# First attention's stage: gate and up products as 64-row halves of TensorE's array, with score pairs singly between them

### What does this kernel compute?

```python
xn = _layernorm(x)                       # x: (2, 512, 512)
# first attention, per head, after the rotary embedding
scores = einsum('bhsd,bhtd->bhst', xq, keys) * scale
scores = where(causal, scores, -inf)
out = einsum('bhst,bhtd->bhsd', softmax(scores), values)
# first feed-forward: every weight is w * (su @ sv), su and sv of rank 4
a = xn @ (gate_w * (gate_su @ gate_sv)).T
b = xn @ (up_w * (up_su @ up_sv)).T
d = silu(a) * b
x = x + out @ w_o + d @ (down_w * (down_su @ down_sv)).T
```

### What does the change do?

Between steps 4 and 212 each 128-row product becomes two 64-row products, one on rows 0 to 63 and one on rows 64 to 127, issued in turn. The low half is one job (12 products into one bank) ahead of the high half, and the second half to come to a job adds to the bank that the first has begun. Products get a third bank, and the ring of the key scores and values has two instead of three. The bursts are dissolved: ten of twelve steps hold one pair of score products, in which the maxima's side has been arranged to 512 columns throughout. The transposes of the maxima and the factor products are also cut to 64 rows. The products with the values stay 128 rows deep.

```diff
 class UpInRing(Up):
 
 
+    FIRST_HALVED, LAST_HALVED = 1, 4 * (CH0 - 1)
+    LOW_JOBS = [1, 3, 2, *range(4, 4 * CH0 - 5), 4 * CH0 - 4, 4 * CH0 - 5]
+    HIGH_JOBS = [2, 1, *range(3, 4 * CH0 - 6), 4 * CH0 - 5, 4 * CH0 - 6, 4 * CH0 - 4]
+    BEGUN_HIGH = [2, 4 * CH0 - 5]
+    PASSES = 3 * NC
...
     def product_bank(self, o, b, k):
-        return self.banks[k]
+        job = 4 * o + 2 * b + k
+        return self.ring.bank(("product", job)) if job == self.LAST_HALVED else self.banks[job % 3]
...
+    def pe_factor_half(self, pe, o, k, n, rows):
+
+        if n == 0:
             self.ring.free(pe, ("factor", o, k))
-        self.gate_and_up(pe, self.factor_bank(o, k), o, k)
+        at, c = D + 2 * o * P, 2 * k + n
+        mm = pe.matmul(self.factor_bank(o, k)[:, 2 * n * P:2 * (n + 1) * P], self.lr[rows, c * P:(c + 1) * P],
+                       self.lr[rows, at:at + 2 * P], start=True, stop=True)
+        if n == 1:
+            mm.then_inc(self.fac, 1)
...
+    def job_may_begin(self, pe, job):
+
+        o = job // 4
+        pe.wait_ge(self.wlo, 2 * o + 2)
+        if job == self.LAST_HALVED:
+            self.ring.free(pe, ("product", job))
+        elif job in self.first_products:
+            pe.wait_ge(*self.first_products[job])
+        else:
+            before = job - 3 if job - 3 != self.LAST_HALVED else job - 6
+            o, left = divmod(before, 4)
+            pe.wait_ge(self.h if left % 2 else self.u, 2 * o + left // 2 + 1)
...
-LEAD, EVERY = 4, 3
-MAX_PIECES = [(3, h, 1) for h in range(4)] + [(2, h, 1) for h in range(4)] + [(1, 0, 2), (1, 2, 2), (0, 0, 4)]
-MAX_END = [1, 2, 3, 4, 5, 6, 7, 8, 10, 12, 16]
-MAX_BURST = [(0, 2), (2, 5), (5, 8), (8, 11)]
-KEY_PIECES = [(j, i) for i in (3, 2, 1, 0) for j in range(i + 1)]
-KEY_BURST = [(0, 2), (2, 5), (5, 8), (8, 10)]
-KEYS = len(KEY_PIECES)
+    def pe_half(self, pe, n, low):
+
+        jobs, other = (self.LOW_JOBS, self.HIGH_JOBS) if low else (self.HIGH_JOBS, self.LOW_JOBS)
+        rows = slice(0, 64) if low else slice(64, P)
+        job, at = jobs[n // self.PASSES], n % self.PASSES
+        begins = (job in self.BEGUN_HIGH) != low
+        if at == 0 and begins:
+            self.job_may_begin(pe, job)
+        if at == 0 and not begins:
+            begun = [x for x in other if (x in self.BEGUN_HIGH) == low]
+            pe.wait_ge(self.half_mm[0 if not low else 1], begun.index(job) + 1)
+        (o, left), (c, part) = divmod(job, 4), divmod(at, 3)
+        b, k = divmod(left, 2)
+        w, x = (self.w_hi, self.w_lo, self.w_hi)[part], (self.xT_hi, self.xT_hi, self.xT_lo)[part]
+        last = at == self.PASSES - 1
+        mm = pe.matmul(self.product_bank(o, b, k)[:, :], w[rows, o % 2, c, k, :], x[b][rows, c, :],
+                       start=begins and at == 0, stop=not begins and last, skip_group_check=True)
+        if last:
+            mm.then_inc(self.half_mm[0 if low else 1] if begins else self.mm, 1)
+
+
+LEAD, PERIOD = 7, 12
+HALVED_FROM, WHOLE_FROM = 4, 4 * (UpInRing.LAST_HALVED + 1) - 4 + 4
+MAX_PIECES = [((3, 0),), ((3, 1),), ((3, 2),), ((3, 3),), ((1, 0), (1, 1)), ((1, 2), (1, 3))] + [((2, h), (0, h)) for h in range(REP)]
+MAX_END = [1, 2, 3, 4, 6, 8, 10, 12, 14, 16]
+KEY_PIECES = [(3, 3), (0, 3), (1, 3), (2, 3), (1, 1), (0, 1), (2, 2), (0, 0), (0, 2), (1, 2)]
+PIECES = len(KEY_PIECES)
+ODD_ROWS_END, EVEN_ROWS_FROM = 8, 6
+PIECE_AT, FIRST_MAX_AT = [0, 2, 3, 4, 5, 6, 8, 9, 10, 11], list(range(10))
+VALUES_AT, ODD_ROWS_AT, EVEN_ROWS_AT = 1, 8, 2
 BLOCK_OF = {(j, i): sum(NJ - m for m in range(j)) + i - j for j, i in KEY_PIECES}
-FIRST_MAX_BURST, LAST_KEY_BURST = [(0, 6), (0, 0), (6, 11), (0, 0)], [(0, 5), (0, 0), (5, 10), (0, 0)]
-HIGH_AT, LOW_AT = 3, 0
-FIRST_ROW_AT, EARLY_GATE_AT = 14, 12
-BURSTS = 4 * (GROUPS + 1)
...
+def maxima_at(step):
+    n, rel = divmod(step - LEAD, PERIOD)
+    at = FIRST_MAX_AT if n == 0 else PIECE_AT
+    return (n, at.index(rel)) if 0 <= n < GROUPS and rel in at else None
+
+
+def keys_at(step):
+    n, rel = divmod(step - LEAD, PERIOD)
+    return (n - 1, PIECE_AT.index(rel)) if 1 <= n <= GROUPS and rel in PIECE_AT else None
+
+
+def values_at(step):
+    n, rel = divmod(step - LEAD, PERIOD)
+    return n - 2 if rel == VALUES_AT and 2 <= n < GROUPS + 2 else None
+
+
+def rows_at(step):
+
+    n, rel = divmod(step - LEAD, PERIOD)
+    if rel == ODD_ROWS_AT and 0 <= n < GROUPS:
+        return n, 0
+    if rel == EVEN_ROWS_AT and 1 <= n <= GROUPS:
+        return n - 1, 1
+
+
+def factor_at(step):
+
+    if step == HALVED_FROM + 1:
+        return 1
+    return step // 16 + 1 if step % 16 == 0 and 1 <= step // 16 < CH0 - 1 else None
+
+
+def halves(step):
+    return [(o, b) for o in range(CH0) for b in range(B) if step == GATE_TANH_AT.get((o, b), 16 * o + 8 * b + 4)]
...
-        wide = Ring([e.bank[4], e.bank[3], e.bank[2]], [(up.eff[0], 1), (e.rope_products, 16), (e.rope_products, 24)])
-        narrow = Ring(e.bank[5:8], [(up.eff[1], 1), (e.v_out, 1), (e.v_out, 2)])
-        up.first_factors, up.first_products = e.bank[4:6], (e.rope_products, 20)
+            return 64 * ((g + 1) % 2), (g // 2) % 2
+
+        wide = Ring([e.bank[3], e.bank[5], e.bank[4]], [(e.rope_products, 16), (up.eff[1], 1), (up.eff[0], 1)])
+        narrow = Ring(e.bank[6:8], [(e.v_out, 1), (e.v_out, 2)])
+        up.first_factors = e.bank[4:6]
+        up.first_products = {0: (e.rope_products, 20), 1: (e.rope_products, 20), 2: (e.rope_products, 24)}
...
         def tensor(pe):
-            def max_scores(g, p):
+            begun = {True: 0, False: 0}
+
+            def product_half(low):
+
+                if begun[low] < up.PASSES * len(up.LOW_JOBS):
+                    up.pe_half(pe, begun[low], low)
+                    begun[low] += 1
...
-            def minus_max(g, half):
-                pe.wait_ge(neg_done, 2 * g + 2 - half)
-                row_ring(g, half).free(pe, ("minus_max", g, half))
-                pe.transpose(row_ring(g, half).bank(("minus_max", g, half))[0:2 * REP, 0:P],
-                             negm[:, half].rearrange("p i h -> p (i h)"), e.ident[:, :]).then_inc(neg_mm, 1)
+                i, h = MAX_PIECES[p][n]
+                at, w = sum((x + 1) * P for x, _ in MAX_PIECES[p][:n]), (i + 1) * P
+                mm = pe.matmul(wide.bank(("maxima", g, p))[:, at:at + w], qst[K, slot, h, i * P:(i + 1) * P], kst[K, slot, 0:w],
+                               start=(n == 0), stop=(n == len(MAX_PIECES[p]) - 1), skip_group_check=True)
+                if n == len(MAX_PIECES[p]) - 1:
+                    mm.then_inc(s1_mm, 1)
+
+            def minus_max_low(g, half):
+                pe.wait_ge(neg_done, 2 * g + half + 1)
+                wide.free(pe, ("minus_max", g, half))
+                pe.transpose(wide.bank(("minus_max", g, half))[0:72, 0:64], negm[0:64, half, :],
+                             e.ident[0:64, 0:64]).then_inc(neg_mm, 1)
+
+            def minus_max_high(g, half):
+                pe.wait_ge(neg_mm, 4 * g + 2 * half + 1)
+                pe.transpose(wide.bank(("minus_max", g, half))[0:72, 64:P], negm[64:P, half, :],
+                             e.ident[64:P, 64:P]).then_inc(neg_mm, 1)
...
             def values(g):
 
+                pe.wait_ge(exp_done, PIECES * (g + 1))
                 pe.wait_ge(masked, NJ * (g + 1))
                 narrow.free(pe, ("values", g))
                 b, kv = g // KV, g % KV
                 pe.wait_ge(e.v_out, b + 1)
                 bank = narrow.bank(("values", g))
                 for j in range(NJ):
-                    own = slice(BLOCK_OF[j, j], BLOCK_OF[j, j] + NJ - j)
+                    own = slice(block_of(g, j, j), block_of(g, j, j) + NJ - j)
                     for h in range(REP):
                         last = pe.matmul(bank[32 * h:32 * (h + 1), j * P:], e.v[:, b, j, kv, :], pt[:, own, h, :],
                                          start=(j == 0), stop=(j == NJ - 1), skip_group_check=True)
                 last.then_inc(pv_mm, 1)
 
+            def score_pair(maxima, keys):
+
+                if maxima and not keys:
+                    product_half(True)
+                if maxima:
...
             for step in range(STEPS):
-                if factor_before(step) and factor_before(step)[0] in (2, 5, 8, 11) and factor_before(step)[1] == 0:
-                    pe.wait_ge(e.lr0_lo, 3 + (factor_before(step)[0] - 2) // 3)
                 if step == min(DOWN_FACTOR):
                     pe.wait_ge(lrd_lo, len(LRD0_PARTS))
                 if step in DOWN_FACTOR:
                     e.down0.pe_factor(pe, DOWN_FACTOR[step])
-                if factor_before(step):
-                    up.pe_factor(pe, *factor_before(step))
-                up.pe_step(pe, step // 16, step % 16)
-                if burst_after(step) is not None:
-                    s = stages_of(burst_after(step))
-                    if s["values"] is not None:
-                        values(s["values"])
```

(216 more changed lines are left out.)

160 lines of the change are left out of this document (63 added, 97 removed).

### What does the profiler show before the change?

One profiled execution on the slowest core, in us unless ns is written; L12 is line 12 of the kernel. 1 busy time (PEld: TensorE's weight loads), 2 busy tenths in 40 slices (PEclk: granted clock), 3 DMA queues, 4 the chain that ended last, 5 costly groups with the idle time before them and its releaser, 6 DMA issues.

```text
span 652.4 us, 9996 instructions
## 1 busy us (share of the span) xinstructions
PE 646.9 (99%) x3480; PEld 497.1 (76%) x3480; DVE 414.0 (63%) x988; ACT 286.9 (44%) x558; POOL 243.2 (37%) x244
## 2 busy tenths in 40 slices
PE   8999999999999999999999999999999999999998
PEld 8887666666666666666888788888888888888886
DVE  6958777676777777771577664486655655646502
ACT  4343555455555555544345154264434444443321
POOL 3697333222333223331244548412234323323442
PEclk9999999999999999999999999999999999999999
DMA  9467344152221222030355501401001111112011
GB/s 306 135 177 169 97 120 126 52 152 83 80 79 49 80 80 80 17 114 18 115 166 189 178 11 43 122 1 34 32 34 51 47 33 34 32 35 79 10 55 65
DMA packets 24073, 55.17 MB, mean 85 GB/s; under 512 B 3892, under 2 KB 5144, under 8 KB 22968
## 3 DMA queue, kind: packets, MB, share of 16 engines
q1 hardware_dynamic: 23224, 54.21, 28.1%
q10 hardware_dynamic: 800, 0.33, 0.2%
HBM read 42.86 MB, written 11.54 MB: 83 GB/s over the span
## 4 chain that ended last, share of the span: by engine, by line
PE 95%; DMA 2%; DVE 1%; ACT 1%; POOL 0%; issue 0%; DVEq 0%; ACTq 0%
PE bank L52 26%; PE bank L54 25%; PE bank L53 24%; PE bank L1161 7%; PE bank L1192 6%; PE bank L1179 2%; PE bank L180 2%; DMA w_raw<-in_w_o 1%; PE bank L108 1%; PE bank L1168 1%; PE bank L344 1%; PE bank L1758 1%; DMA x<-in_x 1%; PE bank L728 0%; DVE down_w_lo L366 0%; DVE down_w_eff L353 0%
## 5 line engine op out<-in xcount | busy, mean ns | idle before, releaser
L1105 DVE CUSTOM_DVE_ANT_0 bank<-bank,mask 128x512 f32<-128x512 f32 (+3 forms) x256 | 118.1, 522 | 41.7 <-PE bank L1161 41.6
L217 POOL TENSOR_TENSOR up_w_lo<-up_w_eff,up_w_hi 128x512 fp32r<-128x512 f32 x50 | 67.9, 1367 | 99.0 <-ACT up_w_hi L213 99.0
L382 POOL TENSOR_TENSOR down_h_lo<-hidden,down_h_hi 128x512 fp32r<-128x512 f32 x49 | 64.3, 1314 | 87.9 <-ACT down_h_hi L377 87.9
L52 PE MATMUL bank<-x0T_hi,up_w_hi 128*128 128x512 f32 x224 | 94.3, 421 | 0.0
L1057 ACT ACTIVATE probs<-bank 128x512 f32<-128x512 f32 x160 | 84.5, 597 | 22.0 <-PE bank L1179 22.0
L54 PE MATMUL bank<-x0T_lo,up_w_hi 128*128 128x512 f32 x224 | 88.3, 394 | 0.0
L53 PE MATMUL bank<-x0T_hi,up_w_lo 128*128 128x512 f32 x224 | 87.7, 392 | 0.0
L52 PE MATMUL bank<-down_w_hi,down_h_hi 128*128 128x512 f32 (+1 forms) x202 | 78.8, 390 | 0.2 <-POOL down_h_lo L382 0.2
L53 PE MATMUL bank<-down_w_hi,down_h_lo 128*128 128x512 f32 (+1 forms) x202 | 78.4, 388 | 0.0
L1008 POOL TENSOR_SCALAR_AFFINE_SELECT probs<-probs 128x512 f32<-128x512 f32 x64 | 40.0, 637 | 98.2 <-ACT probs L1057 98.2
L377 ACT ACTIVATE down_h_hi<-hidden 128x512 fp32r<-128x512 f32 x50 | 31.5, 630 | 89.7 <-PE bank L54 89.7
(11 more groups left out here) (176 smaller groups left out, 1393.2 us busy)
## 6 DMA issues: line engine op xcount, KB each, us to landing
w_raw<-in_w_gate_up SPq DMA_DIRECT2D x25, 512.0 KB, 3.4
w_raw<-in_w_down SPq DMA_DIRECT2D x25, 256.0 KB, 2.9
q_stack<-q_hi SPq DMA_DIRECT2D x32, 128.0 KB, 3.5
att<-att_T SPq DMA_DIRECT2D x16, 256.0 KB, 2.1
q_hi<-rope_hi SPq DMA_DIRECT2D x8, 256.0 KB
q_lo<-rope_lo SPq DMA_DIRECT2D x8, 256.0 KB
q_stack<-q_lo SPq DMA_DIRECT2D x16, 128.0 KB, 3.4
attention_or_xn<-att SPq DMA_DIRECT2D x16, 128.0 KB
```

The lines of the kernel that those rows point to most:

```text
L52: pe.matmul(out, w_hi, m_hi, start=first, stop=False, skip_group_check=True)
L217: pool.tensor_tensor(self.half(self.w_lo[:, o % 2], k), self.half(self.w_eff, k), f32(self.half(self.w_hi[:, o % 2], k)), ALU.subtract).th ...
L382: pool.tensor_tensor(self.h_lo[:, k % 2, :], self.hid[:, o, b * S:(b + 1) * S], f32(self.h_hi[:, k % 2, :]), ALU.subtract).then_inc(self.h ...
L1105: dve.tensor_tensor_reduce(out=own, in0=own, in1=e.mask[:, S - w:S], scale=1.0, scalar=NEG, op0=ALU.add, op1=ALU.max, accum_out=rmax[:, i ...
```

### How long did it take before?

| what | value |
|---|---|
| median of 3 runs | 652.94 us |
| profiled execution | 654.15 us, span 652.4 us |
| TensorE busy | 646.9 us (99%), 3480 products |
| VectorE busy | 414.0 us (63%) |
| ScalarE busy | 286.9 us (44%) |
| GpSimd busy | 243.2 us (37%) |
| 240 to 270 us, in the stage | TensorE 30.00 us, VectorE 21.57 us, ScalarE 15.25 us, GpSimd 8.07 us |
| granted TensorE clock, 240 to 270 us | 1.00 |

### Faster or slower?

New time over old: 1.0196, so slower.

The changed kernel takes 666.06 us (median of 4 runs, 663.99 to 667.48) against 652.9 us; the ratio is 1.0196, 95% interval 1.0163 to 1.0229. The forecast was 637 us. The profiled execution, 667.12 us at a mean granted clock of 0.990, is one of the two longer of the four; the two shorter, 663.99 and 664.99 us, had 0.994 and 0.995.

What follows compares the result with a forecast made beforehand. TensorE, never resting from 240 to 270 us, was taken to set the end. Per group 1.64 us saved, less about 0.2 and 0.15, leaves 1.3; times 16, 21 us, less 6 for skew: 637 us, range 628 to 647.

Steps and rivals of the forecast that it cites:

- A half-row pair: On TensorE, score products on the two array halves work side by side, a pair taking 0.23 us like a 128-row product.
- A pair of 0.28 us: Two accumulating streams on TensorE miss the score pairs' rate: 624 slots lose 0.05 us each, about 668 us; slower 0.07.
- A burst of score pairs loses 0.41 us: TensorE bursts lose about 0.41 us switching between whole and half rows; four per group, 1.64 us, saved with half-row pairs.
- what is given back: Per group: about 0.2 us around the 128-row values products, about 0.15 us net for two extra transposes against cheaper factor products.
- the skew of the halves: High half starts each job after the low half drains, up to 0.2 us, paid again in about half of 56 jobs.
- 21 us less 6 us: TensorE saving of 1.3 us per group times 16 groups, 21 us, with 6 us taken off for the halves' skew.
- VectorE would be tight but not binding: VectorE, busy 21.57 of 30 us between 240 and 270 us, would rise to about 80% without setting the time.

### Why was the prediction wrong?

The main cause of the slower time: TensorE, which before was busy for 269.86 of the 270 us from 55 to 325 us, waits 20.9 us in this stage after the change, and loses about 5.8 us more at the lower clock that comes with three of these waits. That is more than the roughly 14 us that half-row mode saves, by the estimate below. Two small edits that leave every half-row product as it is, the row maxima ahead of the weight combines in VectorE's list and the weights' load no longer held back for a later row, bring 666.06 to 650.63 us; with one large load moved behind a row as well it is 647.48 us, against 653.0 us before.

- *A half-row pair (two 64-row products, one on each half of the array) costs the slot of one whole-row product, 0.23 us.* Right: 232.92 to 233.15 us for a pair of accumulating products, and score pairs fit between at the same pace. A pair of 0.28 us, the forecast's way to a slower kernel, did not come.
- *A burst of score pairs loses 0.41 us in going over from whole rows to half rows and back, four times for each of 16 groups; net of what is given back and of the skew of the halves, about 16 us are saved.* Nearly right in size, by an estimate: less its waits and slow clock the changed kernel's span is 638.7 us, and less its waits that of the kernel with all three edits is 637.8 us, which is 13.7 and 14.6 us under 652.4 us. The forecast's own terms, 21 us less 6 us, give 15 us and 638 us, not 637. What each term is worth was not measured.
- *VectorE would be tight but not binding, at about 80%.* This step failed. The share did not rise in the changed kernel: VectorE was busy 20.57 of the 30 us from 240 to 270 us, 21.57 us before. In the kernel with all three edits it is 75% of 60 to 300 us, 73% before. But a share says nothing of the order in the list. Both factor products now go out in one step. They take two of the three banks that they share with the maxima's scores, VectorE combines both (1.28 us) before it reduces the scores already there, and the next scores wait 1.46 us for that bank; seven such waits cost 10.2 us. With only the maxima put ahead of the combines these waits fell to 1.8 us and the kernel took 659.44 us.
- *Transfers have no term in the forecast, so they were taken to keep up.* This failed too. 6.8 us were waits for the 4 KB rows of maxima, one of 4.19 us, behind more than a megabyte that the queue had held back for an earlier row and then sent together. With only this hold shortened both long waits vanished and the kernel took 657.66 us, though one wait of 1.97 us came up at another row; with both edits, and the load of 864 KB moved behind that row, no wait for a row was over 0.6 us.
- *The clock has no term either.* It fell to half around the waits of 2.01, 4.19 and 1.46 us, and pairs then took 0.43 us. In the kernel with all three edits, where no wait in the stage is over 0.8 us, it stayed at 1.00 throughout the stage.

The Trainium skill, page "TensorEngine Tiling (Array Packing)", section "PSUM Bottleneck", says that tiling speeds up TensorE but not the emptying of PSUM, the memory of the banks, which may then bind after a fourfold speedup. The trace agrees in so far as 10.2 us were waits for banks that VectorE had yet to read; here it was the order of its work more than its amount, as the fall to 1.8 us shows.

### What carries over to other kernels?

Where an engine is busy without a gap, price a faster schedule by the slack of each bank and each transfer, and not by the mean share of the other engines: list what stands ahead of each release in the other engine's list, and how many units the ring holds between. When units that share a ring are brought together, put the reading that the next unit needs first. A small transfer on the critical path wants no held-back heap of large ones released just ahead of it: in a queue that runs in order, holding one load back holds all that stands behind it, here for up to 18.6 us.

### What had not been expected of the hardware

The lower clock came with single short rests of an engine that was otherwise full. Of the seven waits of 1.45 to 1.47 us in the changed kernel one was followed by half clock and six were not, nor were the six of 1.43 to 1.47 us in the variant without the hold; all six of 1.97 us and more, in the profiled executions of the changed kernel and its variants, came with it, and in the longest two, of 4.19 and 4.60 us, the clock fell before the wait had ended. One wait of 4.19 us cost about 2.4 us more behind it, and one of 2.01 us about 1.7 us.
